# Loads on two queues in the order of need, a bank for the first keys, three key buffers, and new orders on every engine

**Trace summary.** One profiled execution on the slowest core, in us unless ns is written; L12 is line 12 of the kernel. 1 busy time (PEld: TensorE's weight loads), 2 busy tenths in 40 slices (PEclk: granted clock), 3 DMA queues, 4 the chain that ended last, 5 costly groups with the idle time before them and its releaser, 6 DMA issues.

```text
span 145.3 us, 2720 instructions; the slowest of 8 cores (140.1 to 145.3 us)
## 1 busy us (share of the span) xinstructions
PE 114.4 (79%) x869; PEld 86.0 (59%) x879; DVE 96.9 (67%) x305; ACT 70.4 (48%) x178; POOL 74.3 (51%) x80
## 2 busy tenths in 40 slices
PE   5750889876699999959998698899979987969300
PEld 2130666664466687647785577779767875838300
DVE  5140038977379969534788588684986749798992
ACT  3030104424212568533967554378768983866132
POOL 7999700099700533860727238326595893182300
PEclk9997557996559999986999999999999999999965
DMA  2999000036341004310043000000000000100102
GB/s 47 244 276 318 17 0 0 0 90 124 71 129 42 0 5 107 86 36 5 0 115 90 17 7 0 0 0 7 2 2 5 2 0 0 36 7 0 36 0 72
DMA packets 5776, 7.24 MB, mean 50 GB/s; under 512 B 641, under 2 KB 4865, under 8 KB 5634
## 3 DMA queue, kind: packets, MB, share of 16 engines
q1 hardware_dynamic: 5114, 5.09, 13.5%
q10 hardware_dynamic: 648, 1.98, 4.7%
HBM read 3.26 MB, written 0.52 MB: 26 GB/s over the span
## 4 chain that ended last, share of the span: by engine, by line
PE 30%; DVE 20%; DMA 15%; SPq 10%; POOL 8%; issue 8%; ACT 7%; DVEq 0%; POOLq 0%; ACTq 0%
DMA pack<-params 9%; DMA k_st<-hl 6%; SPq L413 5%; DVE mx L1434 4%; SPq L401 4%; PE bank L623 3%; DVE x_in L1528 3%; PE bank L666 2%; PE bank L626 2%; PE bank L535 2%; PE bank L767 2%; DVE st L1349 2%; PE bank L588 2%; PE bank L691 2%; PE bank L672 2%
## 5 line engine op out<-in xcount | busy, mean ns | idle before, releaser
L1434 DVE TENSOR_REDUCE mx<-bank 128x2 f32<-128x512 f32 (+1 forms) x48 | 31.1, 686 | 11.7 <-PE bank L623 8.5
L1081 ACT ACTIVATE shared<-bank 128x512 f32<-128x512 f32 x48 | 27.1, 597 | 12.1 <-PE bank L666 9.7
L1821 POOL TENSOR_SCALAR_AFFINE_SELECT shared<-shared 128x1024 f32<-128x1024 f32 x16 | 17.7, 1108 | 21.7 <-ACT shared L1081 21.7
L767 PE MATMUL bank<-w_hl,x_hl 128*128 128x256 f32 x96 | 15.7, 281 | 0.0
L626 PE MATMUL bank<-k_st,q_st 128*128 128x512 f32 x32 | 15.4, 500 | 0.0
L1800 POOL MEMSET k_st<- 128x4096 f32 x4 | 14.0, 3511 | 0.0
L666 PE MATMUL bank<-q_st,k_st 128*128 128x256 f32 x64 | 13.9, 317 | 0.0
L767 PEld LDWEIGHTS bank<-w_hl,x_hl 128*128 128x128 f32 x96 | 13.6, 188 | 0.0
L623 PE MATMUL bank<-k_st,q_st 128*128 128x256 f32 x32 | 10.7, 418 | 2.9 <-DMA k_st<-hl 2.9
L691 PE MATMUL bank<-shared,v_aug 128*32 128x256 f32 x128 | 10.7, 396 | 0.4 <-POOL shared L1821 0.3
L672 PE MATMUL bank<-q_st,k_st 128*128 128x128 f32 x64 | 10.1, 283 | 0.0
(11 more groups left out here) (149 smaller groups left out, 251.4 us busy)
## 6 DMA issues: line engine op xcount, KB each, us to landing
q_st<-hl SPq DMA_DIRECT2D x12, 128.0 KB
k_st<-hl SPq DMA_DIRECT2D x21, 64.0 KB
pack<-params ACTq DMA_DIRECT2D x1, 1228.0 KB, 13.3
out<-u_lin SPq DMA_DIRECT2D x4, 128.0 KB, 1.8
pack<-params SPq DMA_DIRECT2D x1, 449.0 KB, 13.8
pack<-params SPq DMA_DIRECT2D x1, 385.0 KB, 12.9
pack<-params SPq DMA_DIRECT2D x1, 352.0 KB, 6.2
xT<-x_t ACTq DMA_DIRECT2D x1, 256.0 KB, 6.3
```

The lines of the kernel that those rows point to most:

```text
L767: last = mm(dst, x1_hl[b % 2][:, part, t * P:(t + 1) * P], w_hl[:, w_part, cols], start=False, stop=(part, w_part) == (0, 1))
L1081: run(dst, src, ACT.Exp, scale=SCALE)._wait_ge(b_ready.sem, b_ready.at(s, slot + 1)).then_inc(b_used.sem, 1)
L1434: vec.tensor_reduce(dst, src, AX.X, ALU.max)._wait_ge(a_ready.sem, a_ready.at(b, slot + 1)).then_inc(a_used.sem, 1)
L1821: gp.affine_select(out=blocks, in_=blocks, compare_op=ALU.is_ge, fill=0.0, base=0, pattern=[[0, 2 * G], [1, P]], channel_multiplier=-1)._w ...
```

**Old kernel.**

| | before |
|---|---|
| median of 3 runs | 146.84 us (146.15 to 147.1) |
| profiled execution | 146.85 us |
| its span, slowest core (core 0) | 145.3 us, mean granted clock 0.897 |
| spans of the other cores | 140.1 to 143.5 us, clock 0.896 to 0.929 |
| PE, DVE, ACT, POOL busy (slowest core) | 114.4, 96.9, 70.4, 74.3 us |
| DMA packets of the program | 7.24 MB, 3.26 MB of it read from HBM |

**Reference program.**

```python
# x: (32, 256, 128)
q, k, v = phi(x @ W_q), phi(x @ W_k), x @ W_v        # phi = elu + 1, 64 features
o_t = (sum_{s<=t} k_s v_s^T) q_t / max(z_t . q_t, 1e-6)
x = layernorm(x + o @ W_o)

q_in = rope(x)                                        # queries and keys; values use x
scores = causal(q @ k.T * scale)                      # 16 heads
x1 = ln1(x + softmax(scores) @ v @ out_proj.T + b)
gates = softmax(x1 @ gate_w.T + gate_b); top 2 of 8
moe = sum over the top 2 of gate * (x1 @ expert_w[e].T + expert_b[e])
x = layernorm(x + ln2(x1 + moe))
```

**Modification.**

1. `params` is cut into five sections instead of four: the experts' weights, 512 KB, stand last and alone. SyncE issues section 0, `x_in[0]`, section 2 and section 3; ScalarE issues section 1 (identity, output weights of the linear attention, causal mask) first, then `xT_1`, `x_in[1]` and section 4.
2. The first sequence's keys go to bank `PV` instead of sharing `MA` with its queries, and the semaphores `qk_ready`, `hi_ready` and `lo_ready` count queries and keys apart.
3. There are three key buffers, `k_st[b % 3]`, instead of four. The fourth sequence's keys wait for the first one's last `b_unit`, and GpSimd sets the constants of three.
4. PE runs more `fill` matmuls in the linear attention (17 behind `warm_up` and `ones` instead of 5), and the last part has `fill_tail` calls of 1, 2, 12, 2 and 3 instead of 3, 2, 2 and 5.
5. The call lists of all engines are laid anew: on PE `b_unit` calls stand more often one behind another, between groups of `a_unit`; and the experts of a sequence stand closer together.

```diff
@@ constants
+NK = 3
-    ("w_expert", E * D), ("ln1_w", D), ("ln1_b", D), ("ln2_w", D), ("ln2_b", D),
+    ("ln1_w", D), ("ln1_b", D), ("ln2_w", D), ("ln2_b", D),
+    ("w_expert", E * D),
-SECTIONS = (0, PACK["ident"][0], PACK["rope_cos"][0], PACK["above"][0], PACK_W)
+SECTIONS = (0, PACK["ident"][0], PACK["rope_cos"][0], PACK["above"][0], PACK["w_expert"][0], PACK_W)
-        k_st = ring("k_st", NB, [P, HH, 2, T], F32R)
+        k_st = ring("k_st", NK, [P, HH, 2, T], F32R)
+        def key_part(b):
+            return PV[:, 0:T] if b == 0 else MA[:, T:2 * T]
-        qk_ready = signal("qk_ready")
+        qk_ready = signal("qk_ready", 2)
...
@@ SyncE
             def key_rows(b, hp):
-                sp.wait_ge(k_set[b].sem, k_set[b].at(0))
+                if b < NK:
+                    sp.wait_ge(k_set[b].sem, k_set[b].at(0))
+                else:
+                    sp.wait_ge(b_ready.sem, b_ready.at(b - NK))
...
             section(0)
             inputs(0)
-            section(1)
             section(2)
+            section(3)
             shift_rows(0)
+            shift_rows(1)
+            shift_rows(2)
             query_rows(0)
             key_rows(0, 0)
-            shift_rows(1)
-            shift_rows(2)
+            expert_bias()
             query_rows(1)
...
@@ PE
             def queries_keys(b):
-                for n in range(2):
-                    last = mm(MA[:, n * T:(n + 1) * T], cut["w_qk"][:, n * D:(n + 1) * D], xqT[:, 1, :],
-                              start=True, stop=True)
+                for n, dst in enumerate((MA[:, 0:T], key_part(b))):
+                    done = mm(dst, cut["w_qk"][:, n * D:(n + 1) * D], xqT[:, 1, :], start=True, stop=True)
                     if n == 0:
-                        last._wait_ge(xqT_ready.sem, xqT_ready.at(b))
-                last.then_inc(qk_ready.sem, 1)
+                        done._wait_ge(xqT_ready.sem, xqT_ready.at(b))
+                    done.then_inc(qk_ready.sem, 1)
...
             ones(0)
-            fill(3)
+            ones(1)
+            fill(6)
             lin_projections(0)
-            ones(1)
-            fill(1)
+            fill(2)
             lin_keys(0)
             lin_scores(0)
             lin_denominators(0)
             lin_output(0, 0)
+            lin_output(0, 1)
             lin_projections(1)
-            lin_output(0, 1)
-            fill(1)
+            fill(3)
+            lin_keys(1)
+            fill(3)
+            inputs(0)
+            fill(3)
+            queries_keys(0)
+            lin_scores(1)
+            values(0)
             value_bias_turned()
-            lin_scores(1)
-            inputs(0)
-            lin_keys(1)
-            queries_keys(0)
+            lin_denominators(1)
             lin_output(1, 0)
+            inputs(1)
             lin_output(1, 1)
-            values(0)
-            lin_denominators(1)
-            inputs(1)
+            value_bias_out()
             queries_keys(1)
-            value_bias_out()
...
             b_unit(0, 0, 2)
+            b_unit(0, 1, 0)
             a_unit(1, 1, 1)
+            inputs(2)
+            b_unit(0, 1, 1)
+            b_unit(0, 1, 2)
+            weighted(0, 0)
+            b_unit(0, 2, 0)
+            b_unit(0, 2, 1)
+            queries_keys(2)
+            b_unit(0, 2, 2)
+            b_unit(0, 3, 0)
+            weighted(0, 1)
+            b_unit(0, 3, 1)
             a_unit(1, 1, 2)
...
             context_turned(3)
-            experts(2, 1)
+            experts(2, 3)
             output(3)
-            experts(2, 2)
-            experts(2, 3)
-            fill_tail(2)
+            fill_tail(12)
             x1_turned(3)
             fill_tail(2)
             logits(3)
-            fill_tail(5)
+            fill_tail(3)
@@ ScalarE
             def loads():
+                section(1)
                 act.dma_start(xT_1[:, :], xt_d).then_inc(xt_landed.sem, 16)
                 act.dma_start(x_in[1][:, :, :], x_v[1, :, :, :]).then_inc(x_landed[1].sem, 16)
-                cols = slice(SECTIONS[3], SECTIONS[4])
-                act.dma_start(pack[:, cols], pack_d[:, cols]).then_inc(loaded[3].sem, 16)
+                section(4)
...
@@ VectorE
             lin_residual(0)
             statistics0(0)
+            lin_residual(1)
             moments0(0)
-            query_map(1)
+            statistics0(1)
+            moments0(1)
             key_map(1)
             norm0(0)
             rotary(0)
-            lin_residual(1)
-            statistics0(1)
-            moments0(1)
...
```

More of the change, by code:

```diff
@@ L256, in expert_bank_user @@
             return b - 1, ep + 2
-        loaded = [signal(f"loaded{i}", 1, 16) for i in range(4)]
+        loaded = [signal(f"loaded{i}", 1, 16) for i in range(5)]
         xt_landed = signal("xt_landed", 1, 16)
@@ L271, in build @@
         q_set = [signal(f"q_set{b}") for b in range(NB)]
-        k_set = [signal(f"k_set{b}") for b in range(NB)]
+        k_set = [signal(f"k_set{b}") for b in range(NK)]
         one_set = signal("one_set")
@@ L315, in build @@
         stack_landed = [signal(f"stack_landed{b}", NSTACK, 16) for b in range(NB)]
-        shift_landed = [signal(f"shift_landed{b}", 2, 16) for b in range(NB)]
+        shift_landed = [signal(f"shift_landed{i}", 2, 16) for i in range(NK)]
         a_ready = signal("a_ready", UNITS)
@@ L391, in expert_bias @@
             def expert_bias():
-                for b in range(NB):
-                    sp.wait_ge(shift_landed[b].sem, shift_landed[b].at(0))
+                for i in range(NK):
+                    sp.wait_ge(shift_landed[i].sem, shift_landed[i].at(0))
                 sp.dma_start(eb_row, eb_d)._wait_ge(u_ready.sem, u_ready.at(NB - 1)).then_inc(eb_loaded.sem, 16)
@@ L623, in a_unit @@
                         last = mm(bank_[:, 2 * i * P:2 * (i + 1) * P], q_st[b][:, 2 * c + i, 0:P],
-                                  k_st[b][:, 2 * c + i, :, 0:P], start=False, stop=i == 1)
+                                  k_st[b % NK][:, 2 * c + i, :, 0:P], start=False, stop=i == 1)
                 else:
-                    first = mm(bank_[:, :], q_st[b][:, 2 * c + n - 1, P:T], k_st[b][:, 2 * c + n - 1, :, :],
+                    first = mm(bank_[:, :], q_st[b][:, 2 * c + n - 1, P:T], k_st[b % NK][:, 2 * c + n - 1, :, :],
                                start=True, stop=False)
@@ L811, in _ @@
             a_unit(1, 0, 1)
+            b_unit(0, 0, 0)
             maxima_turned(0, 1)
-            b_unit(0, 0, 0)
             b_unit(0, 0, 1)
@@ L823, in _ @@
             a_unit(1, 2, 0)
-            queries_keys(2)
-            b_unit(0, 1, 2)
+            b_unit(0, 3, 2)
+            values(2)
             a_unit(1, 2, 1)
-            b_unit(0, 2, 0)
-            weighted(0, 0)
+            weighted(0, 2)
+            weighted(0, 3)
+            maxima_turned(1, 0)
             a_unit(1, 2, 2)
[L830 to L834, removed]
+            by_token(0, 0)
@@ L835, in _ @@
+            by_token(0, 1)
             a_unit(1, 3, 0)
+            context_turned(0)
             a_unit(1, 3, 1)
-            maxima_turned(1, 0)
+            output(0)
+            b_unit(1, 0, 0)
             a_unit(1, 3, 2)
-            b_unit(0, 3, 1)
-            weighted(0, 2)
+            b_unit(1, 0, 1)
+            b_unit(1, 0, 2)
             maxima_turned(1, 1)
-            b_unit(0, 3, 2)
+            b_unit(1, 1, 0)
             a_unit(2, 0, 0)
             a_unit(2, 0, 1)
-            b_unit(1, 0, 0)
@@ L846, in _ @@
[L846 to L851, removed]
             inputs(3)
-            by_token(0, 0)
-            a_unit(2, 1, 2)
-            b_unit(1, 1, 0)
             b_unit(1, 1, 1)
-            a_unit(2, 2, 0)
+            b_unit(1, 1, 2)
+            weighted(1, 0)
+            b_unit(1, 2, 0)
+            b_unit(1, 2, 1)
             queries_keys(3)
-            by_token(0, 1)
@@ L860, in _ @@
[L860 to L870, removed]
             b_unit(1, 2, 2)
             weighted(1, 1)
+            b_unit(1, 3, 0)
+            b_unit(1, 3, 1)
+            a_unit(2, 0, 2)
+            x1_turned(0)
+            b_unit(1, 3, 2)
@@ L873, in _ @@
+            a_unit(2, 1, 0)
+            a_unit(2, 1, 1)
+            a_unit(2, 1, 2)
+            logits(0)
+            weighted(1, 2)
+            weighted(1, 3)
+            a_unit(2, 2, 0)
+            values(3)
+            by_token(1, 0)
+            a_unit(2, 2, 1)
+            by_token(1, 1)
             maxima_turned(2, 0)
+            a_unit(2, 2, 2)
+            a_unit(2, 3, 0)
+            context_turned(1)
+            a_unit(2, 3, 1)
             a_unit(2, 3, 2)
-            b_unit(1, 3, 0)
+            output(1)
@@ L876, in _ @@
             a_unit(3, 0, 0)
[L877 to L885, removed]
             b_unit(2, 0, 0)
             b_unit(2, 0, 1)
-            weighted(1, 3)
+            experts(0, 0)
+            a_unit(3, 0, 1)
             b_unit(2, 0, 2)
+            b_unit(2, 1, 0)
```

(232 more changed lines are left out.)

161 lines of the change are left out of this document (74 added, 87 removed).

**Estimate beforehand.** It took a starting load, then a chain through the linear attention to the first scores, then PE to bound the kernel. Sum: 146.84 - 4.6 (5.4 won, 0.8 given back, new order zero) = 142.2 us, range 138.8 to 145.8.

**Effect.** Change in run time: -7.9%.

The changed kernel takes 135.03 us (median of 4 runs, 134.84 to 135.84) where the kernel before took 146.5 us in the same comparison: a ratio of 0.9215 with a 95% interval of 0.9155 to 0.9275. The profiled execution took 135.05 us. Its slowest core is core 4 with a span of 133.5 us and a mean granted clock of 0.985; before it was core 0 with 145.3 us and 0.897.

What follows compares the result with a forecast made beforehand.

Steps and rivals of the forecast that it cites:

- start of the chain: Load at the kernel's start, said to bound it first, ahead of the linear attention up to the first scores; 5.4 us won.
- The wait: PE's 5.45 us standstill ahead of the matmul on section 1: earlier load lets it start at about 9.6 us, 5.4 won.
- The way from there to the first scores: Stretch from the matmul on section 1 to the first scores: 0.8 us lost, clock gain zero, first scores near 33.8 us.
- 0.8 us given back: Linear attention: VectorE puts a residual and statistics of the second sequence ahead of the first one's norm, costing 0.8 us.
- more clock counted as zero: From 15 to 38.4 us, at granted clock 0.72, more filling matmuls may raise the clock; counted as zero.
- Behind the first scores: PE nearly full there, so the earlier start mostly reaches the end, 4.6 us; new order zero, doubt about 2 us.
- The strongest way to end slower: Runs of b_unit: PE waits for ScalarE's 597 ns passes; 36 units at 0.15 us cost 5.4 us, ending near 147.6.

**Why the prediction was wrong: the direction held, the clock was priced at zero.**

The forecast was 142.2 us with a range of 138.8 to 145.8; the kernel takes 135.03 us instead of 146.5, ratio 0.9215 (0.9155 to 0.9275). It named the right start of the chain and missed most of what follows from it.

The main cause is the order of the loads, and it works twice. The matmul on section 1 no longer waits for a section that was third on its queue: with the new loads alone it started at 8.77 us instead of 14.97 on the slowest cores. And since PE no longer stands still for 5.45 us there, its granted clock does not fall to half. With the new loads alone the first scores started at 29.02 us instead of 38.40 (29.1 instead of 36.5 on the median core), and the kernel took 137.8 us in its profiled execution; put back into the changed kernel, the old loads cost 7.0 us (142.07 us instead of 135.03). The second cause is the clock farther on. With filling matmuls in the remaining holes on top of the new loads, and every other call in its old place, the time behind the first scores fell from 106.5 to 103.5 us on the median core (105.0 before, 102.7 in the changed kernel), and the kernel took 136.23 us where the kernel before took 145.3. The changed kernel has no fills there; its new lists leave PE no such hole. With the head's lists as before and the new ones only behind it, 103.3 us were needed there, against 106.5 with old lists throughout and the same loads.

Step by step:

- **The wait: 5.4 us won.** Right in cause, too large in the changed kernel: 3.70 us, since its first projections ran from 8.32 us, mostly at half speed, behind six fills (2.35 us for a group that took 1.52 us before). The keys' features, which the matmul on section 1 also needs, were therefore written at 11.22 us and not at 9.41, and it started at 11.27 us, not at 9.6. With the new loads alone 6.2 us were won.
- **The way from there to the first scores: 0.8 us given back, more clock counted as zero.** This is the step that failed. The stretch took 19.59 us instead of 23.43, 3.84 us won. The 0.8 us given back for VectorE's new order are about right: from that matmul to the first transposes of the normed tokens it took 8.27 us with the old lists and 8.92 with the new ones, at full clock in both on the median core. What was missing is the clock. The page showed the price beforehand: a granted clock of 0.72 from 15 to 38.4 us, and four matmuls that took 2.05 us where such a group takes 1.03 us at full clock. With the old, late loads and PE kept busy by 23 more fills in the wait, the stretch from that matmul to the first transposes of the normed tokens took 8.16 us instead of 11.57, and the kernel 142.64 us (ratio 0.9719, 0.9645 to 0.9793). So the clock alone, with no transfer and no needed call moved, was worth 3.4 us in that stretch, of which 2.3 us reached the first scores on the median core.
- **Behind the first scores: the same work, zero with doubt of 2 us.** 4.26 us were won on the slowest cores, 2.3 us on the median ones. The slowest core of the kernel before had two more stretches at a low clock, one around its first scores and one behind a wait for the third sequence's keys:

```profile
35.00:40.00 5.00, 3.82 (x11) 2.80 (x12) 1.84 (x6) 1.22 (x3) 3.97 (x2) 0.50 0.38 89
...
65.00:70.00 5.00, 5.00 (x40) 3.92 (x40) 2.34 (x4) 2.45 (x6) 0.43 (x1) 0.73 0.01 3
```

  These are stages of the kernel before (busy PE, PEld, DVE, ACT, POOL, then PEclk); PE is busy all of the last one, but much of that at half speed. A busy share near one hides this, and the forecast read it as "full". Not every hole brings the fall. The waits for the third sequence's keys on that core, and on core 3 of the same execution, whose clock then reads 1.00:

```profile
63.32 0.38 PE L621 MATMUL bank<-above_b,ident_b 128*128 128x512 bf16 x1 [1.70 <-DMA k_st<-hl]
...
61.19 0.38 PE L621 MATMUL bank<-above_b,ident_b 128*128 128x512 bf16 x1 [1.87 <-DMA k_st<-hl]
```

```profile
65.00:70.00 5.00, 4.82 (x46) 3.97 (x45) 3.78 (x9) 4.03 (x7) 3.46 (x2) 1.00 0.00 0
```

  In the kernel before all eight cores waited there, 1.34 to 1.97 us, and the clock fell on two. In the changed kernel no core waits over 1 us behind its first scores up to 70 us, and on none does the clock fall. Filling matmuls reach all but 0.8 us of what it wins here on the median core; new lists, the third key buffer and the tail's fills share what is left.
- **The metric is the slowest core.** The forecast shifted one core's timeline. In the kernel before the eight cores needed 104.3 to 107.5 us behind their first scores, and the two with the lowest clock were the longest, 0.897 with 106.9 us and 0.896 with 107.5 us; they are the two on which the clock fell behind the wait for the third sequence's keys, the six others needed at most 105.1 us. In the changed kernel all eight needed 102.6 or 102.7 us. The median core gained 8.9 us of span, the slowest 11.8.
- **The strongest way to end slower: runs of b_unit that wait for ScalarE.** It did not come. ScalarE's pass still takes 600 ns, and the time behind the first scores in the new order is 0.8 us shorter than in the old one at full clock (102.7 against 103.5 us).

The Trainium skill, "TensorE: Matmul & The Clock Gate", section "Part 1: The HAM clock gate", states two levels, 1.2 and 2.4 GHz, with the lower one as the default that activity releases. This trace agrees: stretches lie at 0.50 or 1.00 with mixtures between, the falls looked at here follow a hole of PE, and once filling matmuls stood in the holes of 1.62 to 2.13 us, the clock fell behind them on none of the eight cores. But holes as long, 1.73 us ahead of the changed kernel's first scores among them, also went by without a fall.

Three things stay open. How the last 0.8 us behind the first scores split between lists, the third key buffer and the tail's fills was not tried, nor was the third buffer alone. What the new head brings is not settled: with the old one the first scores came 1.0 us earlier on the median core, but 0.6 us more was needed behind them. And the cut of the head's fills from 17 to 5 gave 136.07 us (ratio 0.9281, 0.9235 to 0.9327), too near to 135.03 us to call.

**What to carry to other kernels.**

Read the granted clock of a stretch before pricing its work: work behind a hole of PE can run at half speed, so a wait may cost more than its length, here 5.45 us of waiting and 3.4 us in the stretch behind it. Put the first transfer that gates PE at the head of a queue of its own, and where a wait can't be removed, fill it with matmuls of no use, and time all cores, since a hole that all of them have can bring the fall on a few only, and these were the slowest here. A new order of calls has two worths: at the same clock it brought 0.8 us behind the first scores here, and by leaving PE no hole it did what fills had to do in the old order, 106.5 to 103.3 us on the median core.

**What the runs showed of the hardware.**

The granted clock's record is not to be trusted at the very start. From 0 to 5 us it says 1.00 in every kernel here, and from 5 to 10 us in the changed one, but in the changed kernel the seven warming matmuls of 512 columns took 3.15 us, six more of the same form 2.74 us at 5.65 us, and twelve took 2.75 us later:

```profile
1.61 3.15 PE L491 MATMUL bank<-ones_r 128*128 128x512 bf16 x7 [1.61 <-DVE ones_r L1317]
...
5.65 2.74 PE L491 MATMUL bank<-ones_r 128*128 128x512 bf16 x6
...
115.34 2.75 PE L506 MATMUL bank<-ones_r 128*128 128x512 bf16 x12
```

That is 0.45 or 0.46 us each against 0.23 us: half speed. When the engine came to full speed differed: the first projections took 1.52 us on the slowest core of the kernel with the new loads alone and 2.35 us in the changed kernel, though the latter had run three more fills ahead of them. Nor does a hole's length tell whether the clock falls: behind waits of 1.34 to 1.97 us in the same place of one execution it fell on two cores of eight, after 1.70 and 1.97 us, and not after 1.87 us on a third.
